# A quantised feed-forward stage whose middle transposes move from TensorE to the DMA engines

## The chip, the cores and the metric

One core of a Trainium2 chip runs the whole program. A time is the device time of one execution in microseconds (us); it is given as the median of several runs. One execution was also recorded by the hardware profiler, and the views below are of that one. The engines are TensorE (PE, with its weight loads as PEld), VectorE (DVE), ScalarE (ACT), GpSimd (POOL) and SyncE (SP, which here only issues DMAs); 16 DMA engines move data.

## What is computed

A two-layer block over 4 x 512 tokens of width 512. The stage that matters is the feed-forward of the first layer, with activations rounded to 8 bits and ternary weights:

```python
def _bitlinear(x, w):
    return jnp.einsum('bsd,od->bso', _act_quant(x), _weight_quant(w))
...
h = x * jax.lax.rsqrt(jnp.mean(x * x, axis=-1, keepdims=True) + EPS) * w_norm
gv = _bitlinear(h, w_gv)                 # 512 -> 4096
value, gate = jnp.split(gv, 2, axis=-1)
u = value * jax.nn.silu(gate)            # 2048 wide
out = _bitlinear(u, w_out)               # 2048 -> 512
return residual + out
```

`_act_quant` scales each token's row by 127 over its largest magnitude and rounds. So u of a token must be complete before any of it can be rounded, and the rounded u must be turned (features on partitions) before the second matmul.

## The kernel before

The program runs its stages one after the other with a barrier between them; `quantised_ffn` is the second. It works on 16 tiles of 128 tokens, with one instruction stream for each engine and semaphores between them; each engine executes its stream in order. Buffers of a tile are double, by q = s % 2 of tile s.

For tile s the work is this. VectorE makes h (line 720), GpSimd multiplies the weights of the norm in (518), VectorE takes the largest magnitude (724) and the scale (714 to 716), ScalarE rounds (`round_h`, 632), VectorE casts to `hq` (`finish_h`, 729), TensorE transposes it (`turn_h`, 541), ScalarE copies it to `hqT` (607). The wide matmul (`wide`, 551) has four chunks n of 512 columns, each with a gate and a value product of four matmuls; the two products of a chunk fill a pair of PSUM banks, and pairs alternate (n % 2). ScalarE takes the silu of the gate (616), VectorE multiplies the value in (`gate`, 735). When u is whole, VectorE takes its largest magnitude (740) and the scale, ScalarE scales and rounds it in two halves (`round_u`, 627), VectorE casts them to `uq` (`whole_u`, 746). TensorE transposes uq in 16 blocks into `psU`, two PSUM banks (`turn_u`, 561), ScalarE copies them in two halves to `uT` (`turned_u`, 621), TensorE multiplies by `w_out` (`narrow`, 570), 16 matmuls, and VectorE adds the result to X (`final`, 755).

The order on TensorE in step s is: wide chunks 0 and 1 of tile s, transposes of u of tile s - 1, wide chunks 2 and 3, transposes of h of tile s + 1, narrow of tile s - 1. On VectorE: `whole_u` of s - 1, h of s + 1, gates 0 and 1, scale of h, gate 2, `finish_h`, gate 3, reduction over u and its scale, `final` of s - 1. On ScalarE: silu 0 and 1, `turned_u`, silu 2, `round_h`, silu 3, `turned_h`, the residual's part, a piece of side work, `round_u`.

The side work serves a later stage. SP loads an array `whole` of 7440 KB in one DMA once `w_out` is ready (495); in 12 pieces ScalarE makes its upper half (640) and GpSimd its lower half (525), and SP stores both to DRAM (500), two DMAs of 310 KB a piece.

PSUM holds 8 banks: one for the transposed h, four for two wide pairs, two for `psU`, one for narrow's result. DMA transposes are used elsewhere in the program: line 1275 has eight that turn 128 tokens of 1024 bf16 in SBUF into SBUF, and lines 1290 and 1924 turn rows of the same size from DRAM.

Of the kernel before, what the change touches and what calls it, by code (L numbers as in the profile page):

```python
# [14 lines left out]
F32, BF16, I32, U32 = mybir.dt.float32, mybir.dt.bfloat16, mybir.dt.int32, mybir.dt.uint32  # L15
ALU, ACT, AX = mybir.AluOpType, mybir.ActivationFunctionType, mybir.AxisListType

P = 128
B, S, D = 4, 512, 512
CTX = 128  # L20
NT, TB = B * S // P, S // P
DC = D // P
HID = 4 * D
HC = HID // P
# [13 lines left out]
PIECES = 12  # L38
# [413 lines left out]
def quantised_ffn(nc, io, k):  # L452

    with ExitStack() as ctx:
        c = Scope(nc, ctx, "ffn")
# [5 lines left out]
        sg = c.sb("sg", [P, 2, D])  # L461
        u = c.sb("u", [P, 2, HID])
        uq = c.sb("uq", [P, 2, HID], BF16)
        uT = c.sb("uT", [P, 2, HC, P], BF16)
        res = c.sb("res", [P, 2, D])

        am, sc, fx = c.sb("am", [P, 2]), c.sb("sc", [P, 2]), c.sb("fx", [P, 2])
        am2, sc2, f2 = c.sb("am2", [P, 2]), c.sb("sc2", [P, 2]), c.sb("f2", [P, 2])
        back = c.sb("back", [P, 2])
        psT = c.ps("psT", [P, DC, P], BF16)  # L470
        psG = [c.ps(f"psG{i}", [P, D]) for i in range(4)]
        psU = c.ps("psU", [P, HC, P], BF16)
        psO = c.ps("psO", [P, D])
        s_vpe, s_rstd, s_ms, s_rms = c.sem("variance"), c.sem("rstd"), c.sem("mean_square"), c.sem("rms")
        s_norms, s_wout = c.sem("norms_made"), c.sem("w_out_made")
# [3 lines left out]
        s_gate_ps, s_val_ps = c.sem("gate_ps"), c.sem("value_ps")  # L479
        s_sg, s_u = c.sem("silu"), c.sem("u")  # L480
        s_sc2, s_mag, s_uq = c.sem("u_scale"), c.sem("u_rounded"), c.sem("uq")
        s_uT_ps, s_uT = c.sem("uT_ps"), c.sem("uT")
        s_o_ps, s_x = c.sem("out_ps"), c.sem("x_written")
        s_dve0, s_dve = c.sem("vector_order_before"), c.sem("vector_order")
        s_in, s_hi, s_lo, s_out = c.sem("pieces_loaded"), c.sem("pieces_hi"), c.sem("pieces_lo"), c.sem("pieces_stored")
# [2 lines left out]
        FIRST = 2  # L488
        block = ctx.enter_context(nc.Block())

        @block.sync
        def _(sp):

            sp.wait_ge(s_wout, 4)
            sp.dma_start(flat[:, PIECE:(PIECES + 1) * PIECE], io.whole).then_inc(s_in, 16)
            for i in range(PIECES):
                sp.wait_ge(s_lo, i + 1)
                at = 2 * PIECE * i
                for half, dram in enumerate((io.hi, io.lo)):
                    sp.dma_start(dram[:, i * PIECE:(i + 1) * PIECE],  # L500
                                 flat16[:, at + half * PIECE:at + (half + 1) * PIECE]).then_inc(s_out, 16)
            sp.wait_ge(s_out, 32 * PIECES)
# [32 lines left out]
        @block.tensor  # L535
        def _(pe):
            def turn_h(s, q):

                pe.wait_ge(s_hq, s + 1)
                for j in range(DC):  # L540
                    last = nc.tensor.transpose(psT[:, j, :], hq[:, q, j * P:(j + 1) * P], k.identb[:])
                last.then_inc(s_hqT_ps, 1)

            def wide(s, q, chunks):
                for n in chunks:
                    for half, ready, bank in ((1, s_gate_ps, 2 * (n % 2)), (0, s_val_ps, 2 * (n % 2) + 1)):

                        pe.wait_ge(s_sg if half else s_u, 4 * s + max(n - 1, 0))
                        at = half * HID + n * D
                        for j in range(DC):  # L550
                            last = nc.tensor.matmul(psG[bank][:], hqT[:, q, j, :], k.wgv[:, j, at:at + D],  # L551
                                                    start=(j == 0), stop=(j == DC - 1))
                        last.then_inc(ready, 1)

            def turn_u(s, q, first):
                if not first:
                    pe.wait_ge(s_uT, 2 * s)
                for j in range(HC):
                    if j % 8 == 0:
                        pe.wait_ge(s_uq, 2 * s + 1 + j // 8)  # L560
                    last = nc.tensor.transpose(psU[:, j, :], uq[:, q, j * P:(j + 1) * P], k.identb[:])
                last.then_inc(s_uT_ps, 1)

            def narrow(s, q, first):
                pe.wait_ge(s_wout, 4)
                pe.wait_ge(s_uT, 2 * s + 2)
                if not first:
                    pe.wait_ge(s_x, s)
                for j in range(HC):
                    last = nc.tensor.matmul(psO[:], uT[:, q, j, :], k.wout[:, j, :], start=(j == 0), stop=(j == HC - 1))  # L570
                last.then_inc(s_o_ps, 1)

            def step(s, q, first=False, second=False, more=True, last=False):
                if not last:
                    pe.wait_ge(s_hqT, s + 1)
                    wide(s, q, (0, 1))
                if not first:
                    turn_u(s - 1, 1 - q, second)
                if not last:
                    wide(s, q, (2, 3))  # L580
                if more and not last:
                    turn_h(s + 1, 1 - q)
                if not first:
                    narrow(s - 1, 1 - q, second)

            turn_h(0, 0)
            step(0, 0, first=True)
            step(1, 1, second=True)
            step(2, 0)
            with pe.Fori(1, NT // 2 - 1) as j:  # L590
                for q in (1, 0):
                    step(2 * j + 2 - q, q)
            step(NT - 1, 1, more=False)
            step(NT, 0, last=True)

        @block.scalar
        def _(act):
# [7 lines left out]
            def turned_h(s, q):  # L605
                act.wait_ge(s_hqT_ps, s + 1)
                act.activation(hqT[:, q], psT[:], ACT.Copy).then_inc(s_hqT, 1)  # L607

            def silu(s, q, chunks):
                for n in chunks:  # L610
                    act.wait_ge(s_gate_ps, 4 * s + n + 1)
                    if n >= 2:
                        act.wait_ge(s_u, 4 * s + n - 1)
                    else:
                        act.wait_ge(s_u, 4 * s)
                    act.activation(sg[:, n % 2, :], psG[2 * (n % 2)][:], ACT.Silu, scale=fx[:, q:q + 1]).then_inc(s_sg, 1)  # L616

            def turned_u(s, q):
                act.wait_ge(s_uT_ps, s + 1)
                for h in range(2):  # L620
                    act.activation(uT[:, q, h * 8:(h + 1) * 8, :], psU[:, h * 8:(h + 1) * 8, :], ACT.Copy).then_inc(s_uT, 1)

            def round_u(s, q):

# [5 lines left out]
            def round_h(s, q):  # L630
                act.wait_ge(s_hs, s + 1)
                act.activation(hw[:, q, :], hw[:, q, :], ACT.Identity, scale=sc[:, q:q + 1],
                               bias=k.round[:, 0:1]).then_inc(s_hm, 1)
# [9 lines left out]
            def step(s, q, first=False, second=False, more=True, last=False, piece=None, begin=False):  # L643
                if not last:
                    silu(s, q, (0, 1))
                if not first:
                    turned_u(s - 1, 1 - q)
                if not last:
                    silu(s, q, (2,))
                    if more:  # L650
                        round_h(s + 1, 1 - q)
                    silu(s, q, (3,))
                    if more:
                        turned_h(s + 1, 1 - q)
                if not first:
                    normed(s - 1, 1 - q, second)
                if piece is not None:
                    upper(piece, begin)
                if not last:
                    round_u(s, q)  # L660
# [19 lines left out]
        def _(dve):  # L680
# [37 lines left out]
            def normed_h(s, q):  # L718

                dve.tensor_scalar(hw[:, q, :], k.X[:, s, :], k.mv[:, s, 0:1], rms[:, bass.ds(s, 1)], ALU.subtract, ALU.mult).then_inc(s_ln, 1)  # L720
# [10 lines left out]
            def gate(s, q, chunks):  # L731
                for n in chunks:
                    dve.wait_ge(s_val_ps, 4 * s + n + 1)
                    dve.wait_ge(s_sg, 4 * s + n + 1)
                    dve.scalar_tensor_tensor(u[:, q, n * D:(n + 1) * D], psG[2 * (n % 2) + 1][:], fx[:, q:q + 1],  # L735
                                             sg[:, n % 2, :], ALU.mult, ALU.mult).then_inc(s_u, 1)

            def scale_u(s, q, link):
# [39 lines left out]
            def step(s, q, link, more, first=False):  # L778
                whole_u(s - 1, 1 - q)
                if more:  # L780
                    normed_h(s + 1, 1 - q)
                gate(s, q, (0, 1))
                if more:
                    prepare_h(s + 1, 1 - q, link)
                gate(s, q, (2,))
                if more:
                    finish_h(s + 1, 1 - q)
                gate(s, q, (3,))
                scale_u(s, q, link)
                final(s - 1, 1 - q, first)  # L790
# [11 lines left out]
            for t in range(TB):  # L802
                last = dve.bn_aggr(k.mv[:, t, :], k.st[:, t, :])
# [1402 lines left out]
```

## Time and profile before

| | us |
|---|---|
| median of 3 runs | 1245.35 (1243.71 to 1247.55) |
| profiled execution | 1243.12 |
| its span | 1241.5 |
| busy in the span: PE / DVE / ACT / POOL | 1004.9 / 670.0 / 600.0 / 638.9 |

The span runs from the first to the last record of the profiler. Busy shares are means over stages with different limits; the quantised stage lies from about 132 to 354 us, and a tile of it takes 12 us in steady state. An idle time in brackets stands before the instruction and names what ended it. Matmuls overlap, so the duration of one is longer than the distance from one to the next.

### The profile page before, as it was taken

The numbers are of one execution on the slowest core, as the hardware profiler recorded it, in microseconds if no ns is written. First come the engines' busy times: TensorE is split into PE (matmuls) and PEld (weight loads), VectorE is DVE, ScalarE is ACT, GpSimd is POOL, SyncE is SP. The second block draws the span as 40 slices with busy tenths as digits, with TensorE's granted clock in tenths as the row PEclk, the third lists the DMA queues.
The fourth block names the chain that finished last, engine by engine and source line by source line (L and its number), as shares of the span: only waits on it lengthen the run. The fifth ranks groups of instructions, "written<-read, shape, count | busy, mean of one in ns | idle before, by whom it ended". The sixth has DMA issues, their size and how long they took to land. (4 is left out here: it accounts for less than half of the span.)

```text
span 1241.5 us, 21303 instructions
## 1 busy us (share of the span) xinstructions
PE 1004.9 (81%) x7294; PEld 545.6 (44%) x7295; DVE 670.0 (54%) x1261; ACT 600.0 (48%) x1020; POOL 638.9 (51%) x647
## 2 busy tenths in 40 slices
PE   4660289999958988799999999979898999989910
PEld 2330144444424554555555555443344555545500
DVE  3999588888756976645665562346411111111125
ACT  1773468888746996766665656121201222212200
POOL 1100202333214996979687689633715360898255
PEclk9975599999966999889989999979989999989955
DMA  8303051111149920201020002432956573989258
GB/s 305 164 0 135 0 247 42 61 41 61 41 83 390 387 64 2 52 25 16 1 69 2 1 19 51 141 79 74 296 169 166 158 224 84 273 249 267 74 160 262
DMA packets 130776, 153.22 MB, mean 123 GB/s; under 512 B 82000, under 2 KB 87888, under 8 KB 129808
## 3 DMA queue, kind: packets, MB, share of 16 engines
q1 hardware_dynamic: 111040, 97.08, 25.5%
q0 software_dynamic: 12224, 42.74, 10.4%
q10 hardware_dynamic: 7440, 12.46, 2.8%
q8 instruction: 44, 0.72, 0.2%
q14 instruction: 28, 0.23, 0.1%
HBM read 81.71 MB, written 55.85 MB: 111 GB/s over the span
## 5 line engine op out<-in xcount | busy, mean ns | idle before, releaser
L1601 DVE TENSOR_REDUCE mid_mx<-mid_psM 128x1 f32<-128x512 f32 x256 | 168.1, 683 | 40.4 <-PE mid_psM L986 38.8
L1439 ACT ACTIVATE routed_place<-mid_psS 128x512 f32<-128x512 f32 x256 | 148.2, 600 | 63.8 <-PE mid_psS L997 62.7
L1301 POOL TENSOR_TENSOR routed_place<-routed_place 128x512 bf16<-128x512 f32 x161 | 169.3, 1080 | 6.1 <-ACT routed_place L1439 6.1
L1868 POOL TENSOR_TENSOR routed_place<-routed_place 128x3840 bf16<-128x3840 f32 (+1 forms) x22 | 107.3, 4888 | 35.1 <-DMA routed_place<-in_w2T 35.0
L551 PE MATMUL ffn_psG<-first_wgv,ffn_hqT 128*128 128x512 bf16 x512 | 118.2, 385 | 1.4 <-ACT ffn_hqT L607 1.4
L2073 DVE TENSOR_TENSOR moe_hT<-moe_psH,moe_hT 128x256 bf16<-128x256 f32 x40 | 17.0, 425 | 184.1 <-ACT moe_hT L2039 184.1
L986 PE MATMUL mid_psM<-mid_KT,routed_place 96*128 96x512 bf16 x256 | 105.2, 413 | 9.7 <-DVE mid_mx L1601 5.9
L997 PE MATMUL mid_psS<-routed_place,mid_KT 98*128 98x512 bf16 x256 | 101.3, 400 | 4.3 <-ACT routed_place L1439 3.5
L1973 PE MATMUL moe_psA<-routed_place,routed_xin 128*128 x480 | 84.6, 327 | 12.6 <-POOL routed_place L1870 5.8
L1993 PE MATMUL moe_psY<-routed_place,moe_hT 128*128 x360 | 88.6, 390 | 2.5 <-DVE moe_hT L2074 2.5
L2045 ACT ACTIVATE moe_y<-moe_psY 128x512 f32<-128x512 f32 x40 | 23.9, 597 | 136.7 <-PE moe_psY L1993 136.7
L1301 POOL TENSOR_TENSOR mid_E_lo<-routed_place 128x512 bf16<-128x512 f32 (+1 forms) x79 | 82.6, 1074 | 2.1 <-ACT routed_place L1439 2.1
L1973 PE MATMUL moe_psB<-routed_place,routed_xin 128*128 x480 | 81.7, 319 | 0.0
L1100 PE MATMUL mid_psW<-routed_place 128*128 128x512 bf16 x336 | 79.0, 386 | 3.2 <-DMA routed_place<-mid_rows 2.7
L551 PEld LDWEIGHTS ffn_psG<-first_wgv,ffn_hqT 128*128 128x128 bf16 x512 | 50.0, 99 | 60.2 <-issue 3.5
L518 POOL TENSOR_TENSOR ffn_hw<-ffn_hw,first_wnorm 128x512 f32<-128x512 f32 x16 | 20.3, 1273 | 99.2 <-DVE ffn_hw L720 99.2
L1973 PEld LDWEIGHTS moe_psA<-routed_place,routed_xin 128*128 128x128 bf16 x480 | 47.1, 99 | 51.2 <-issue 23.4
L570 PE MATMUL ffn_psO<-first_wout,ffn_uT 128*128 128x512 bf16 x256 | 60.1, 389 | 2.1 <-issue 2.1
L1973 PEld LDWEIGHTS moe_psB<-routed_place,routed_xin 128*128 128x128 bf16 x480 | 46.8, 98 | 25.2
L735 DVE SCALAR_TENSOR_TENSOR ffn_u<-ffn_psG,ffn_fx,ffn_sg 128x512 f32<-128x512 f32 x64 | 46.6, 748 | 19.8 <-ACT ffn_sg L616 16.4
L2113 POOL DMA_INDIRECT sum_g<-experts_out,kept_slot x32 | 34.1, 1064 | 44.3 <-PEq L2099 34.9
L1993 PEld LDWEIGHTS moe_psY<-routed_place,moe_hT 128*128 128x128 bf16 x360 | 35.2, 98 | 44.0 <-issue 4.6
(273 smaller groups left out, 2113.1 us busy)
## 6 DMA issues: line engine op xcount, KB each, us to landing
tokens_sorted<-mid_hT SPq DMA_DIRECT2D x12, 1024.0 KB, 13.3
experts_out<-moe_y ACTq DMA_DIRECT2D x40, 256.0 KB, 2.2
routed_place<-in_w1T POOLq DMA_DIRECT2D x12, 704.0 KB, 5.7
routed_place<-in_w3T POOLq DMA_DIRECT2D x12, 704.0 KB, 6.8
first_raw<-in_w_gvT SPq DMA_DIRECT2D x4, 2048.0 KB, 15.1
experts_out<-mid_hT SPq DMA_DIRECT2D x8, 1024.0 KB, 13.3
first_raw<-in_whole SPq DMA_DIRECT2D x1, 7440.0 KB, 20.5
routed_place<-in_w2T POOLq DMA_DIRECT2D x12, 512.0 KB, 7.7
```

The lines of the kernel that those rows point to most:

```text
L551: last = nc.tensor.matmul(psG[bank][:], hqT[:, q, j, :], k.wgv[:, j, at:at + D], start=(j == 0), stop=(j == DC - 1))
L570: last = nc.tensor.matmul(psO[:], uT[:, q, j, :], k.wout[:, j, :], start=(j == 0), stop=(j == HC - 1))
L735: dve.scalar_tensor_tensor(u[:, q, n * D:(n + 1) * D], psG[2 * (n % 2) + 1][:], fx[:, q:q + 1], sg[:, n % 2, :], ALU.mult, ALU.mult).then_ ...
L986: nc.tensor.matmul(psM[n % 2][:], QT[0:K3, G % 4, h, i * P:(i + 1) * P], KT[0:K3, b % 2, g, :], start=True, stop=True).then_inc(s_mx_ps, 1)
L997: nc.tensor.matmul(psS[q % 3][:], KT[0:KM, b % 2, G % GROUPS, j * P:(j + 1) * P], QT[0:KM, G % 4, h, :], start=True, stop=True).then_inc(s ...
L1100: last = nc.tensor.matmul(bank[:], SU[:, lo, at:at + P], tTh[:, b % 2, a, j, :], start=(n == 0), stop=(n == 3 * DC - 1))
L1301: pool.tensor_tensor(E_lo[n % 3][:, c0:c1], E[n % 3][:, c0:c1], E_hi[n % 3][:, c0:c1], ALU.subtract).then_inc(s_elp, 1)
L1439: act.activation(E[n % 3][:, j * CH:(j + 1) * CH], psS[q % 3][:], ACT.Exp, scale=HEAD_SCALE).then_inc(s_e, 1)
L1601: dve.tensor_reduce(mx[:, G % 2, h, i:i + 1], psM[n % 2][:], AX.X, ALU.max, negate=True).then_inc(s_mx, 1)
L1868: last = eng.tensor_tensor(r.wlo[:, slot, at], r.w[:, slot, at], r.whi[:, slot, at], ALU.subtract)
L1973: last = nc.tensor.matmul(out[:, 0:INTER], xT[:, q, a, j, :], halves(slot, at + j * INTER, INTER)[lo], start=(n == 0), stop=(n == 3 * DC - 1))
L1993: last = nc.tensor.matmul(out[:], hT[0:m, q, a, j, :], halves(slot, W2 + j * D, D)[lo][0:m], start=(n == 0), stop=(n == 3 * len(IC) - 1))
```

## The change

The 16 transposes of uq on TensorE and ScalarE's copies of them go. SP issues two DMA transposes for each tile instead, SBUF to SBUF, one for each half of uq, as soon as VectorE has made that half, and from the third tile on when narrow of two tiles ago is done. The stores of the side work stay on SP's stream and come behind the transposes of tile i + 3. The load of `whole` stays ahead of all. Narrow waits for both DMAs of its tile (16 counts each). The two banks of `psU` become a third pair for the wide products, and a chunk n waits for the pair of chunk n - 3 instead of chunk n - 2.

```diff
-        psG = [c.ps(f"psG{i}", [P, D]) for i in range(4)]
-        psU = c.ps("psU", [P, HC, P], BF16)
+        psG = [c.ps(f"psG{i}", [P, D]) for i in range(6)]
+        pair = lambda q, n: (n + q) % 3
...
             sp.wait_ge(s_wout, 4)
             sp.dma_start(flat[:, PIECE:(PIECES + 1) * PIECE], io.whole).then_inc(s_in, 16)
-            for i in range(PIECES):
+            for s in range(NT):
+                for h in range(2):
+                    sp.wait_ge(s_uq, 2 * s + 1 + h)
+                    if s >= 2:
+                        sp.wait_ge(s_o_ps, s - 1)
+                    sp.dma_start_transpose(uT[:, s % 2, h * 8:(h + 1) * 8, :],
+                                           uq[:, s % 2, h * 8 * P:(h + 1) * 8 * P]).then_inc(s_uT[s % 2], 16)
+                i = s - FIRST - 1
+                if not 0 <= i < PIECES:
+                    continue
                 sp.wait_ge(s_lo, i + 1)
...
-                        pe.wait_ge(s_sg if half else s_u, 4 * s + max(n - 1, 0))
+                        pe.wait_ge(s_sg if half else s_u, 4 * s + max(n - 2, 0))
...
-            def turn_u(s, q, first):
-                if not first:
-                    pe.wait_ge(s_uT, 2 * s)
-                for j in range(HC):
-                    if j % 8 == 0:
-                        pe.wait_ge(s_uq, 2 * s + 1 + j // 8)
-                    last = nc.tensor.transpose(psU[:, j, :], uq[:, q, j * P:(j + 1) * P], k.identb[:])
-                last.then_inc(s_uT_ps, 1)
...
-                pe.wait_ge(s_uT, 2 * s + 2)
+                pe.wait_ge(s_uT[q], 32 * use)
...
-                if not first:
-                    turn_u(s - 1, 1 - q, second)
...
-            def turned_u(s, q):
-                act.wait_ge(s_uT_ps, s + 1)
-                for h in range(2):
-                    act.activation(uT[:, q, h * 8:(h + 1) * 8, :], psU[:, h * 8:(h + 1) * 8, :], ACT.Copy).then_inc(s_uT, 1)
...
-                if not first:
-                    turned_u(s - 1, 1 - q)
```

## Rows read from the trace of the kernel before

**Rows 1.** Busy time by stretch, one tile: stretch, length, PE, PEld, DVE, ACT, POOL, clock, DMA, GB/s.

```profile
231.07:243.06 11.99, 11.64 (x70) 5.73 (x69) 10.23 (x19) 9.84 (x13) 3.86 (x3) 1.00 0.14 53
```

**Rows 2.** Groups of PE instructions, 195 to 327 us: count, busy, mean ns, idle before.

```profile
L551 PE MATMUL ffn_psG<-first_wgv,ffn_hqT 128*128 128x512 bf16 x352 | 79.6, 379 | 0.0
```

**Rows 3.** Timeline of one tile: start, length, engine, line, operation [idle before, what ended it].

```profile
231.07 2.29 DVE L740 TENSOR_REDUCE ffn_am<-ffn_u 128x1 f32<-128x2048 f32 x1
...
233.77 0.16 DVE L716 RECIPROCAL ffn_sc<-ffn_am 128x1 f32<-128x1 f32 x1
...
233.97 2.37 ACT L627 ACTIVATE ffn_u<-ffn_u,kept_round,ffn_sc 128x1024 f32<-128x1024 f32 x2
...
236.38 0.69 DVE L746 TENSOR_SCALAR ffn_uq<-ffn_u 128x1024 bf16<-128x1024 f32 x1 [0.44 <-ACT ffn_u L627]
...
237.28 1.06 PE L561 MATMUL ffn_psU<-kept_identb,ffn_uq 128*128 128x128 bf16 x16
...
238.18 3.62 PE L551 MATMUL ffn_psG<-first_wgv,ffn_hqT 128*128 128x512 bf16 x16
238.38 1.94 ACT L621 ACTIVATE ffn_uT<-ffn_psU 128x1024 bf16<-128x1024 bf16 x2 [0.88 <-PE ffn_psU L561]
238.91 0.69 DVE L724 TENSOR_REDUCE ffn_am<-ffn_hw 128x1 f32<-128x512 f32 x1
...
240.02 0.16 DVE L716 RECIPROCAL ffn_sc<-ffn_am 128x1 f32<-128x1 f32 x1
...
240.77 0.82 ACT L632 ACTIVATE ffn_hw<-ffn_hw,kept_round,ffn_sc 128x512 f32<-128x512 f32 x1
...
241.48 0.69 ACT L616 ACTIVATE ffn_sg<-ffn_psG,ffn_fx 128x512 f32<-128x512 f32 x1
241.66 0.42 DVE L729 TENSOR_SCALAR ffn_hq<-ffn_hw 128x512 bf16<-128x512 f32 x1
...
242.14 0.40 PE L541 MATMUL ffn_psT<-kept_identb,ffn_hq 128*128 128x128 bf16 x4 [0.34 <-DVE ffn_hq L729]
242.27 0.75 DVE L735 SCALAR_TENSOR_TENSOR ffn_u<-ffn_psG,ffn_fx,ffn_sg 128x512 f32<-128x512 f32 x1 [0.19 <-ACT ffn_sg L616]
...
242.37 3.62 PE L570 MATMUL ffn_psO<-first_wout,ffn_uT 128*128 128x512 bf16 x16
...
243.06 2.29 DVE L740 TENSOR_REDUCE ffn_am<-ffn_u 128x1 f32<-128x2048 f32 x1
```

**Rows 4.** DMA issues: queue, count, size each, median us from issue to landing.

```profile
first_raw<-in_whole SPq DMA_DIRECT2D x1, 7440.0 KB, 20.5
...
routed_place<-routed_xin SPq DMA_TRANSPOSE x8, 3.1
...
sim_bk<-in_b_k ACTq DMA_DIRECT2D x1, 0.5 KB, 11.2
```

**Rows 5.** Line 1275 alone: ns on SP's queue, least, median, most.

```profile
L1275 SPq DMA_TRANSPOSE routed_place<-routed_xin x8: 1237/1241/2104, 505.9 to 823.5; - x8
```

**Rows 6.** Timeline of the stage's first tiles.

```profile
163.47 1.29 DVE L746 TENSOR_SCALAR ffn_uq<-ffn_u 128x1024 bf16<-128x1024 f32 x2
163.58 0.34 SPq L495 DMA_DIRECT2D first_raw<-in_whole  x1
...
170.40 3.62 PE L570 MATMUL ffn_psO<-first_wout,ffn_uT 128*128 128x512 bf16 x16
...
183.09 2.29 DVE L740 TENSOR_REDUCE ffn_am<-ffn_u 128x1 f32<-128x2048 f32 x1
```

**Rows 7.** DMA issues from 926 to 927 us, behind SP's expert weights.

```profile
routed_xin<-tokens_sorted SPq DMA_TRANSPOSE x1, 8.6
```

**Rows 8.** Timeline of PE, the matmuls that read that transpose's result.

```profile
935.56 1.65 PE L1973 MATMUL moe_psA<-routed_place,routed_xin 128*128 x5 [3.06 <-DMA routed_xin<-tokens_sorted]
```

**Rows 9.** Timeline of the stage's last tile.

```profile
343.07 1.50 DVE L746 TENSOR_SCALAR ffn_uq<-ffn_u 128x1024 bf16<-128x1024 f32 x2
...
347.37 5.83 PE L570 MATMUL ffn_psO<-first_wout,ffn_uT 128*128 128x512 bf16 x16 [2.07 <-issue]
```

More of the change, by code:

```diff
@@ L481, in quantised_ffn @@
         s_sc2, s_mag, s_uq = c.sem("u_scale"), c.sem("u_rounded"), c.sem("uq")
-        s_uT_ps, s_uT = c.sem("uT_ps"), c.sem("uT")
+        s_uT = [c.sem(f"u_turned{i}") for i in range(2)]
         s_o_ps, s_x = c.sem("out_ps"), c.sem("x_written")
@@ L545, in wide @@
                 for n in chunks:
-                    for half, ready, bank in ((1, s_gate_ps, 2 * (n % 2)), (0, s_val_ps, 2 * (n % 2) + 1)):
-                        pe.wait_ge(s_sg if half else s_u, 4 * s + max(n - 1, 0))
+                    for half, ready, bank in ((1, s_gate_ps, 2 * pair(q, n)), (0, s_val_ps, 2 * pair(q, n) + 1)):
+                        pe.wait_ge(s_sg if half else s_u, 4 * s + max(n - 2, 0))
                         at = half * HID + n * D
@@ L553, in wide, with narrow @@
                         last.then_inc(ready, 1)
-            def turn_u(s, q, first):
-                if not first:
-                    pe.wait_ge(s_uT, 2 * s)
-                for j in range(HC):
-                    if j % 8 == 0:
-                        pe.wait_ge(s_uq, 2 * s + 1 + j // 8)
-                    last = nc.tensor.transpose(psU[:, j, :], uq[:, q, j * P:(j + 1) * P], k.identb[:])
-                last.then_inc(s_uT_ps, 1)
-            def narrow(s, q, first):
+            def narrow(s, q, first, use):
                 pe.wait_ge(s_wout, 4)
-                pe.wait_ge(s_uT, 2 * s + 2)
+                pe.wait_ge(s_uT[q], 32 * use)
                 if not first:
@@ L571, in narrow, with step @@
                 last.then_inc(s_o_ps, 1)
-            def step(s, q, first=False, second=False, more=True, last=False):
+            def step(s, q, use, first=False, second=False, more=True, last=False):
                 if not last:
@@ L583, in step @@
                 if not first:
-                    narrow(s - 1, 1 - q, second)
+                    narrow(s - 1, 1 - q, second, use)
             turn_h(0, 0)
-            step(0, 0, first=True)
-            step(1, 1, second=True)
-            step(2, 0)
+            step(0, 0, 0, first=True)
+            step(1, 1, 1, second=True)
+            step(2, 0, 1)
             with pe.Fori(1, NT // 2 - 1) as j:
                 for q in (1, 0):
-                    step(2 * j + 2 - q, q)
-            step(NT - 1, 1, more=False)
-            step(NT, 0, last=True)
+                    step(2 * j + 2 - q, q, j + 1)
+            step(NT - 1, 1, NT // 2, more=False)
+            step(NT, 0, NT // 2, last=True)
         @block.scalar
@@ L615, in silu @@
                         act.wait_ge(s_u, 4 * s)
-                    act.activation(sg[:, n % 2, :], psG[2 * (n % 2)][:], ACT.Silu, scale=fx[:, q:q + 1]).then_inc(s_sg, 1)
-            def turned_u(s, q):
-                act.wait_ge(s_uT_ps, s + 1)
-                for h in range(2):
-                    act.activation(uT[:, q, h * 8:(h + 1) * 8, :], psU[:, h * 8:(h + 1) * 8, :], ACT.Copy).then_inc(s_uT, 1)
+                    act.activation(sg[:, n % 2, :], psG[2 * pair(q, n)][:], ACT.Silu, scale=fx[:, q:q + 1]).then_inc(s_sg, 1)
             def round_u(s, q):
@@ L734, in gate @@
                     dve.wait_ge(s_sg, 4 * s + n + 1)
-                    dve.scalar_tensor_tensor(u[:, q, n * D:(n + 1) * D], psG[2 * (n % 2) + 1][:], fx[:, q:q + 1],
+                    dve.scalar_tensor_tensor(u[:, q, n * D:(n + 1) * D], psG[2 * pair(q, n) + 1][:], fx[:, q:q + 1],
                                              sg[:, n % 2, :], ALU.mult, ALU.mult).then_inc(s_u, 1)
```

## The prediction

> **What bounds the kernel now.** The change touches only the quantised stage, so I first ask what sets the pace of one token tile there. The table of busy times over one tile's stretch, from one reduction over u to the next, is read first: 11.99 us, TensorE busy 11.64 of them at the full granted clock, VectorE 10.23, ScalarE 9.84, DMA engines at 0.14 [rows 1]. So TensorE is nearly full, with two other engines close behind; a change that frees 1 us of TensorE can run into them at once. The groups of instructions over eleven such tiles come next: the 352 wide matmuls (line 551) had 0.0 us of idle time before them [rows 2]. So nothing waits for a PSUM pair in steady state.
>
> Third, the timeline of one tile [rows 3]; the reader should follow two rings through it. Ring A is today's: the 16 transposes of uq on TensorE (237.28), ScalarE's copy of them (238.38, 1.94 long), a silu, `round_h` (240.77), `finish_h` (241.66), the transposes of h (242.14, TensorE's only idle time, 0.34, for VectorE's `hq`), narrow (242.37), the next tile's first two wide chunks, and the transposes again: 12.0 us. Ring B has no TensorE work in it: reduction over u (231.07), `round_u` on ScalarE (233.97), second half of uq (236.38), the new h and its weighting on GpSimd, reduction over h (238.91), its scale (240.02), `round_h`, the last silu (241.48), the last gate (242.27), the next reduction (243.06).
>
> **The change in steady state.** It removes 16 transposes from TensorE: 238.18 - 237.28 = 0.90 us a tile. It removes 1.94 us of ScalarE copies, and with them ring A. Subtracting only these would make a tile 12.0 - 0.90 = 11.1 us. But ring B is left, and it is what is late next. Worked out from the starts in [rows 3]: reduction to `round_u` 2.90; to the second half of uq 2.41; through the new h and GpSimd to the reduction over h 2.53; to the reciprocal of its scale 1.11; reciprocal to ScalarE 0.20 (as 233.77 to 233.97); `round_h` to the last silu 0.71; silu to gate 0.79; gate to the next reduction 0.79. The sum is 11.44. In today's trace ScalarE reached `round_h` only at 240.77, 0.55 after the scale allowed it, held by the copy; this is the 0.55 that goes. A tile becomes 11.44 instead of 12.0 us: 0.56 saved, 13 times (tiles 3 to 15), 7.3 us. TensorE then waits longer ahead of the transposes of h, 0.34 + (0.90 - 0.56) = 0.68 us; that costs nothing more. Bounds: 0.90 a tile if ring B had air that I do not see (11.7 us in all), 0.2 if a hand-over takes longer in the new order (2.6). I take 0.56, since each term is a start-to-start distance of one row pair.
>
> The third pair of banks: since line 551 waits for nothing now [rows 2], I cost it at nothing. The wide chunks 2 and 3 come 0.90 earlier, and the older gates are done by then in the same timeline, so two pairs would nearly do as well.
>
> **The transposes, per tile.** Each is 128 x 1024 bf16 from SBUF to SBUF. The trace has eight of that shape and kind (line 1275): 1.24 us to issue on SP's queue, 3.1 us from issue to landing [rows 4, 5]. The second half of uq is done at 236.38 + 0.69 = 237.07; the first half's issue holds the queue until about 237.2, so the second lands at 240.3. Narrow will want it 9.15 after the reduction for `round_h` (the first five terms of ring B), then 0.89, 0.48 and 0.23 later, as from 240.77 to 242.37: at 231.07 + 10.75 = 241.8. So 1.5 us of cover remain: a landing of up to 4.6 us costs nothing, and each us beyond may cost 13. The two stores of a piece are now issued behind the transposes and some 5 us later; nobody waits for them before the end of the block.
>
> [...] The trace shows eight 128 x 128 blocks landing 3.1 us after issue [rows 4], and 16 TensorE transposes in 1.06 us [rows 3]. [...]
>
> **The first tile.** SP's program sends the 7440 KB load of `whole` first, at 163.58, as soon as `w_out` is cut [rows 6]. It takes 20.5 us [rows 4] and lands at 184.1. The first uq is written from 163.47 on (1.29 us for both halves), so its two transposes are issued at about 164.2 and 165.4, on the same queue, right behind that load. What becomes of a transfer behind a large one? On ScalarE's queue a load of 0.5 KB, issued right behind the 1024 KB of `ctxT`, took 11.2 us [rows 4]. A transpose issued behind SP's expert weights took 8.6 us, not 3.1, and TensorE stood 3.06 us waiting for it [rows 7, 8]. So I take it that the queue works in order. The first transposes are then done soon after 184.1: two of 256 KB at the load's own rate (7440 KB in 20.5 us) need 1.4 us; a transpose on an empty queue lands 3.1 - 1.24 = 1.9 after its issue is over. I take 1.9, so 186.0, and as bounds 185.5 and 187.2.
>
> TensorE issues in order. `narrow(0)` waits for both halves, and all of tile 2's wide chunks are queued behind it; VectorE's `final(0)` waits for narrow, and behind that stand uq and the next h. So the stage stands still from about 169.5 (narrow's 170.40 less the 0.90) until narrow starts at about 186.3 [rows 6]. TensorE has been idle for 17 us then. Sixteen narrow matmuls took 5.83 us after an idle time at the end of the stage, against 3.62 in steady state [rows 3, 9]: I take 5.83. From there: `final` and the first half of uq, taken as 0.69 each like the second half [rows 3]; then from the second half of uq to the next reduction, 6.13 (ring B's 11.44 less its first two terms, 5.31). The reduction of tile 2 starts at 186.3 + 5.83 + 1.38 + 6.13 = 199.6. Today it starts at 183.09 [rows 6]. The stage is 16.5 us late there.
>
> **The last tile** has nothing beside it. Today uq (from 343.07, 1.50 long) to narrow at 347.37 [rows 9]. With the DMA the second issue comes at about 345.1, the landing at 348.2 and narrow at 348.4: 1.0 us lost, between 0.8 and 1.5 with the clock.
>
> **Sum:** + 16.5 - 7.3 + 1.0 = + 10.2 us. The profiled execution took 1243.1 us, a span of 1241.5 and 1.6 around it; it would become 1253.3. Its time lies 2.2 under the median of the three runs (1245.35), so the forecast for the median is 1255.5. All later stages start as much later and are unchanged.
>
> **Rivals.** (1) The first transposes are not held by the load, because the transpose has a path of its own or the queue shares the engines between its transfers. Place: tile 0 alone. They would land at about 168.5 to 170, when TensorE reaches narrow anyway; the change gains 0.56 in 15 tiles less 1.0 at the end, 7.4 us, giving 1238. The case decides at a landing of about 176 us: earlier, the change gains, later it loses. For it: no row has a transpose behind one single large load. Against it: the 8.6 and the 11.2 us [rows 4, 7]. Chance 0.12.
> (2) The transposes become the bound in each tile. Two follow each other, with stores behind them, and landing could go from 3.1 towards the 8.6 of [rows 7]. At 8.6 each tile would take 8.6 - 4.6 = 4.0 us above 11.44: 13 x 3.44 + 16.5 + 1.0 = + 62, giving 1307. Against it: in steady state nothing else is on the queue when they are issued. [...] Chance 0.06.
> (3) TensorE's floor is reached: ring B is shorter in the new order, and a tile takes 12.0 - 0.90 - 0.34 = 10.8, saving 1.2. Then 16.5 - 15.6 + 1.0 = + 2, giving 1247, or the stall is some us shorter with the same outcome. Chance 0.08.
>
> **How the numbers follow.** The forecast has 0.74: slower, by the stall of tile 0, which outweighs the gain of all tiles. With its bounds (landing 185.5 to 187.2, gain 0.90 to 0.2 a tile, end 0.8 to 1.5): 16.0 - 11.7 + 0.8 = + 5 to 17.7 - 2.6 + 1.5 = + 17, that is 1250 to 1262. The range goes lower for (3), and 1 us up for the spread of the runs: 1247 to 1263. A measurement of this kernel tells a change of 0.3%, 3.7 us, from none. Slower than that: 0.74 + 0.06; within: 0.08; faster: 0.12.
>
> **What would show it.** In the profile of the changed kernel: TensorE idle for some 17 us before line 570's first matmuls, put down to DMA or to nothing, with the first two transposes landing about 21 us after issue; the starts of the reduction over u (line 740 now) 11.4 us apart from tile 2 on; TensorE waiting for `hq` 0.6 to 0.9 us a tile; later transposes at 3 to 3.5 us; the final narrow 1 us later after uq than now. I am wrong if the first transposes land before 176, or if narrow waits for a DMA in each tile, or if the tiles stay at 12.0 us. A granted clock under 1.00 in steady state, because TensorE now has longer gaps, would also break the sum.

## The result and the profile after

The changed kernel took 1252.3 us (median of 7 runs, 1247.8 to 1254.9), the kernel before 1243.7 us on the same chip (7 runs, 1240.4 to 1247.6). The ratio is 1.0065, with a 95% interval of 1.0045 to 1.0085: 8 us slower, between 5.6 and 10.6. The forecast was slower by 10.2 us, 1255.5 from the earlier median of three runs. The profiled execution took 1249.6 us, its span is 1248.0.

The loss is where it was expected. First the stage's first tiles in the timeline of the changed kernel, to be read against [rows 6]:

```profile
162.00 1.29 DVE L737 TENSOR_SCALAR ffn_uq<-ffn_u 128x1024 bf16<-128x1024 f32 x2
162.12 0.34 SPq L495 DMA_DIRECT2D first_raw<-in_whole  x1
...
185.63 5.55 PE L570 MATMUL ffn_psO<-first_wout,ffn_uT 128*128 128x512 bf16 x16 [17.26 <-DMA ffn_uT<-ffn_uq]
...
198.92 2.29 DVE L731 TENSOR_REDUCE ffn_am<-ffn_u 128x1 f32<-128x2048 f32 x1
```

TensorE stands 17.26 us in front of narrow of tile 0, and the wait ends with the DMA of uT. The busy table of three stretches shows the granted clock as well (columns as in [rows 1]):

```profile
172.00:185.00 13.00, 0.00 (x0) 0.00 (x0) 0.00 (x0) 1.98 (x2) 0.00 (x0) 0.50 0.98 333
185.63:189.60 3.97, 3.97 (x10) 1.48 (x11) 0.00 (x0) 0.00 (x0) 0.00 (x0) 0.50 0.00 0
198.21:201.70 3.49, 3.49 (x20) 1.60 (x18) 3.35 (x5) 2.42 (x3) 0.00 (x0) 1.00 0.00 0
```

For 13 us no engine computes but for 2 us of ScalarE, while the DMA engines are at 0.98. TensorE comes out of it at a granted clock of 0.50, which it has had since 166 us, and has 1.00 again by the next narrow: the 16 matmuls of this narrow take 5.55 us instead of 3.62.

In the DMA issues (columns as in [rows 4]) the load is a little slower than before, and the 32 transposes land in 2.8 us in the median; line 501 alone gives 2.7 to 21.9.

```profile
first_raw<-in_whole SPq DMA_DIRECT2D x1, 7440.0 KB, 21.4
ffn_uT<-ffn_uq SPq DMA_TRANSPOSE x32, 2.8
```

One tile of the timeline in steady state, against [rows 3]:

```profile
233.18 2.29 DVE L731 TENSOR_REDUCE ffn_am<-ffn_u 128x1 f32<-128x2048 f32 x1
...
236.18 2.35 ACT L620 ACTIVATE ffn_u<-ffn_u,kept_round,ffn_sc 128x1024 f32<-128x1024 f32 x2
...
238.56 0.69 DVE L737 TENSOR_SCALAR ffn_uq<-ffn_u 128x1024 bf16<-128x1024 f32 x1 [0.44 <-ACT ffn_u L620]
...
241.10 0.69 DVE L715 TENSOR_REDUCE ffn_am<-ffn_hw 128x1 f32<-128x512 f32 x1
...
242.40 0.81 ACT L625 ACTIVATE ffn_hw<-ffn_hw,kept_round,ffn_sc 128x512 f32<-128x512 f32 x1 [1.24 <-DVE ffn_sc L707]
...
243.12 0.67 ACT L614 ACTIVATE ffn_sg<-ffn_psG,ffn_fx 128x512 f32<-128x512 f32 x1
...
243.73 0.40 PE L550 MATMUL ffn_psT<-kept_identb,ffn_hq 128*128 128x128 bf16 x4 [0.74 <-DVE ffn_hq L720]
...
243.89 0.75 DVE L726 SCALAR_TENSOR_TENSOR ffn_u<-ffn_psG,ffn_fx,ffn_sg 128x512 f32<-128x512 f32 x1 [0.22 <-ACT ffn_sg L614]
...
244.67 2.29 DVE L731 TENSOR_REDUCE ffn_am<-ffn_u 128x1 f32<-128x2048 f32 x1
```

This tile takes 11.49 us; from tile 2 to tile 14 they take 11.43 in the mean, (336.03 - 198.92) / 12. `round_h` now waits for its scale (1.24 us, for VectorE's reciprocal) and no more for a copy; TensorE waits 0.7 us for hq. The stage's end, against [rows 9]:

```profile
346.67 2.29 DVE L731 TENSOR_REDUCE ffn_am<-ffn_u 128x1 f32<-128x2048 f32 x1
...
351.17 1.50 DVE L737 TENSOR_SCALAR ffn_uq<-ffn_u 128x1024 bf16<-128x1024 f32 x2
...
356.10 3.57 PE L570 MATMUL ffn_psO<-first_wout,ffn_uT 128*128 128x512 bf16 x8 [6.81 <-DMA ffn_uT<-ffn_uq]
...
361.79 0.75 DVE L746 SCALAR_TENSOR_TENSOR kept_X<-ffn_psO,ffn_f,ffn_res 128x512 f32<-128x512 f32 x1 [8.27 <-PE ffn_psO L570]
```

The stage can be added up from the reductions over u. Before they start at 156.55 (tile 0), 183.09 (tile 2) and 338.57 (tile 15), and the last `final` at 353.24; after at 155.09, 198.92, 346.67 and 361.79.

| stretch | before | after | difference | forecast |
|---|---|---|---|---|
| tile 0 to tile 2 | 26.54 | 43.83 | + 17.3 | + 16.5 |
| tile 2 to tile 15 | 155.48 | 147.75 | - 7.7 | - 7.3 |
| tile 15 to the last `final` | 14.67 | 15.12 | + 0.5 | + 1.0 |
| sum | 196.69 | 206.70 | + 10.0 | + 10.2 |

The two spans differ by only 6.5 us: in this execution the work ahead of tile 0's reduction was 1.5 us shorter (155.09 against 156.55) and the stages behind 2.1 us. The change touches none of the stages behind; from the last `final` to the end of the span it takes 886.2 to 889.6 us over all eleven traces of this case, so 2.1 us is within their spread.

### The profile page after: what moved, and what is told of

The parts are those of the page before. It is cut to its first block and busy times, and to the rows that moved or that the text cites. A ratio compares the mean times of both kernels' runs of the same rounds, so it can differ in the third digit from the quotient of the medians.

```text
span 1248.0 us, 20686 instructions
## 1 busy us (share of the span) xinstructions
PE 980.1 (79%) x6950; PEld 528.9 (42%) x7039; DVE 671.0 (54%) x1261; ACT 571.8 (46%) x988; POOL 641.1 (51%) x647
## 3 DMA queue, kind: packets, MB, share of 16 engines
q1 hardware_dynamic: 144832, 105.47, 28.6%
q10 hardware_dynamic: 7440, 12.46, 2.8%
## 5 line engine op out<-in xcount | busy, mean ns | idle before, releaser
L560 PE MATMUL ffn_psG<-first_wgv,ffn_hqT 128*128 128x512 bf16 x496 | 113.7, 382 | 5.4 <-DVE ffn_u L726 2.4
L1984 PE MATMUL moe_psY<-routed_place,moe_hT 128*128 (+1 forms) x340 | 83.4, 388 | 3.7 <-DVE moe_hT L2065 2.5
L1091 PE MATMUL mid_psW<-routed_place 128*128 128x512 bf16 x314 | 74.1, 385 | 5.1 <-POOL routed_place L1292 3.3
L614 ACT ACTIVATE ffn_sg<-ffn_psG,ffn_fx 128x512 f32<-128x512 f32 x64 | 41.8, 675 | 38.4 <-PE ffn_psG L560 35.4
L1006 PEld LDWEIGHTS mid_psO<-mid_V,routed_place 128*128 128x128 bf16 x768 | 42.3, 99 | 26.6 <-issue 5.5
## 6 DMA issues: line engine op xcount, KB each, us to landing
first_raw<-in_whole SPq DMA_DIRECT2D x1, 7440.0 KB, 21.4
```

The source lines that it names most:

```text
L1091: last = nc.tensor.matmul(bank[:], SU[:, lo, at:at + P], tTh[:, b % 2, a, j, :], start=(n == 0), stop=(n == 3 * DC - 1))
L1984: last = nc.tensor.matmul(out[:], hT[0:m, q, a, j, :], halves(slot, W2 + j * D, D)[lo][0:m], start=(n == 0), stop=(n == 3 * len(IC) - 1))
```

## The experiments

My theory after the result had two parts. Tile 0's transposes stand in SP's queue behind the 7440 KB load. In steady state ring B, which has no TensorE work, sets the pace. The rivals: for the first, that the DMA engines are full and the queue does not matter, or that the first transpose is slow whatever is ahead of it; for the second, that TensorE or the transposes set the pace.

**The load on ScalarE's queue.** Issued at the same moment, so that SP's queue is empty for tile 0's transposes.

```diff
-            sp.wait_ge(s_wout, 4)
-            sp.dma_start(flat[:, PIECE:(PIECES + 1) * PIECE], io.whole).then_inc(s_in, 16)
...
                     silu(s, q, (0, 1))
+                if second:
+                    act.wait_ge(s_wout, 4)
+                    act.dma_start(flat[:, PIECE:(PIECES + 1) * PIECE], io.whole).then_inc(s_in, 16)
```

> The changed kernel with one edit: the 7440 KB load is issued on ScalarE's queue, at the same moment, so that SP's queue holds nothing ahead of tile 0's transposes. My theory (the queue works in order, the engines would have had room): tile 0's transposes land 3 to 6 us after issue, TensorE no longer stands 17.3 us before narrow of tile 0, and the kernel is 7 us faster than the kernel before (ratio 0.994), 17 us faster than the changed one. Rival (it is the DMA engines that are full: the load is 144 packets in all, 59.5 KB each, and an engine alternates between queues packet by packet): tile 0's transposes still land some 20 us after issue, and the time is that of the changed kernel (ratio 1.0065).

1251.9 us, ratio 1.0064 (1.0042 to 1.0086): nothing gained. The wait in front of narrow stays, in the timeline:

```profile
186.46 5.87 PE L568 MATMUL ffn_psO<-first_wout,ffn_uT 128*128 128x512 bf16 x16 [16.96 <-DMA ffn_uT<-ffn_uq]
```

So the queue alone doesn't explain the cost. The DMA view from 170 to 182 us shows why (queue: packets, MB, share of 16 engines):

```profile
q10 hardware_dynamic: 83, 4.94, 100.6%
q1 hardware_dynamic: 83, 0.02, 0.8%
```

In 12 us the load's queue moved 83 packets, 4.94 MB, and SP's queue also 83 packets, 0.02 MB. Equal counts are what one packet from each queue in turn gives. A packet of the load is 59.5 KB, a whole row of a partition (4.94 MB / 83), and the load is 128 of them and 16 small ones: in the kernel before, its queue moved 144 packets from 163.5 to 184 us, 16 of them under 512 bytes. A transpose is 1056 packets of 248 bytes: SP's queue moved 144832 packets and 105.47 MB in the changed kernel, 111040 and 97.08 in the kernel before, so 33792 and 8.39 MB more for 32 transposes. Shared evenly, that is 66 packets for each of the 16 engines. In the changed kernel itself, the view from 170 to 182 us has only packets of the load:

```profile
q1 hardware_dynamic: 80, 4.76, 97.3%
```

So both happen: on one queue the transposes stand behind the load, and on two they advance one small packet for each big one, 83 to 83. On their own queue they land 21.6 and 20.4 us after issue.

**Short runs.** The same load on ScalarE's queue in two transfers of every other 496 bytes; ScalarE's first use waits for both. The edit is shown against the run above.

```diff
-                    act.dma_start(flat[:, PIECE:(PIECES + 1) * PIECE], io.whole).then_inc(s_in, 16)
+                    runs = lambda a: a.rearrange("p (n t r) -> p n t r", t=2, r=124)
+                    for t in range(2):
+                        act.dma_start(runs(flat[:, PIECE:(PIECES + 1) * PIECE])[:, :, t, :],
+                                      runs(io.whole)[:, :, t, :]).then_inc(s_in, 16)
```

> The whole load on ScalarE's queue again, but in two transfers of every other 496 bytes, so that a packet of it is 496 bytes and no longer 59.5 KB. If the engines alternate packet by packet between queues: tile 0's two transposes (66 packets for an engine each) pass 132 short packets and land 4 to 8 us after issue, and narrow of tile 0 no longer waits, or some us. If what counts is that the load holds the engines until it is done: the transposes land only when it does, 20 us or more after issue. The load itself may take longer with short runs, and then ScalarE's first use of it waits; the total time is no verdict here.

From 160 to 164 us both transposes of tile 0 are issued:

```profile
first_raw<-in_whole ACTq DMA_DIRECT2D x2, 3720.0 KB, 23.8
ffn_uT<-ffn_uq SPq DMA_TRANSPOSE x2, 7.6
```

The 7.6 us are the median of the two, 7.0 and 8.1, and they land long before the load does. From 166 to 170 us, where both queues have work, the load's moved 1650 packets and SP's 1637: nearly equal counts again, now with packets of 0.5 KB and a quarter of a KB. From 162 to 172 us SP's queue moved 2112 packets, which is both transposes whole, 132 for each of the 16 engines. Narrow of tile 0 still starts only at 177.82, but no longer for a DMA. Issuing two transfers of that many short runs held ScalarE's own stream, as its timeline shows:

```profile
161.77 13.62 ACTq L641 DMA_DIRECT2D first_raw<-in_whole  x2
...
175.49 0.69 ACT L612 ACTIVATE ffn_sg<-ffn_psG,ffn_fx 128x512 f32<-128x512 f32 x1 [14.34 <-issue]
```

The silu of tile 1's chunk 2 waited 14.34 us, against 2.99 in the changed kernel, so it came 11 us late, and hq and narrow behind it. This is a single run, 1247.4 us, and its time decides nothing. Its counts support the turn by packets, and it is no cure: a new wait took the old one's place.

**The load in pieces.** Twelve DMAs of 620 KB on SP's queue, each behind the transposes of its tile; ScalarE waits for each piece.

```diff
-            sp.dma_start(flat[:, PIECE:(PIECES + 1) * PIECE], io.whole).then_inc(s_in, 16)
...
+                if s < PIECES:
+                    sp.dma_start(flat[:, PIECE * (s + 1):PIECE * (s + 2)],
+                                 io.whole[:, PIECE * s:PIECE * (s + 1)]).then_inc(s_in[s % 2], 16)
```

> The changed kernel with the load cut into its 12 pieces of 620 KB, each issued on SP's queue behind the transposes of its tile, two tiles ahead of its use. Both theories on the stall (queue order, full engines) expect it to be gone here: tile 0's narrow starts some 1 us earlier than in the kernel before, tiles 11.45 us apart, ratio to the kernel before 0.994 (7.4 us faster: 0.57 in 15 tiles less 1.0 at the end). If something else than the load held tile 0 (a first transpose that is slow by itself, a cold path), the 17.3 us stay and the ratio is 1.006.

1235.5 us, ratio 0.9929 (0.9903 to 0.9955). Narrow of tile 0 starts at 168.60, all 32 transposes land in 2.8 to 2.9 us, and the tiles are 11.42 apart:

```profile
168.60 5.87 PE L573 MATMUL ffn_psO<-first_wout,ffn_uT 128*128 128x512 bf16 x16
...
182.20 2.29 DVE L733 TENSOR_REDUCE ffn_am<-ffn_u 128x1 f32<-128x2048 f32 x1
```

The first transpose is not slow by itself. Narrow of tile 0 still takes 5.87 us: TensorE has stood idle twice just before, 2.44 us for a gate of tile 1 and 2.26 for hq, and the granted clock is 0.50 from 167 to 173 us. So tiles 1 and 2 gain nothing here, 26.68 us from tile 0's reduction to tile 2's against 26.54 before: the first of the two stretches is 1.0 us shorter (13.62), the second 1.1 longer (13.06).

**The pieces in the kernel before.** The same, behind uq of each tile.

> The kernel before with the load in 12 pieces, each issued on SP's queue once uq of its tile is made. It separates what the pieces give by themselves from what the DMA transposes give. Theory: nothing waited for the load in the kernel before, so the time is the same, ratio 1.000 within 0.2%. Rival (shorter loads speed something else up): ratio under 0.998, and the gain of the transposes is smaller by as much.

1243.1 us, ratio 1.0004 (0.9988 to 1.0020). The pieces give nothing by themselves; the gain of the run above belongs to the transposes.

**The load behind tile 0.** One load on SP's queue, after tile 0's two transposes.

```diff
-            sp.wait_ge(s_wout, 4)
-            sp.dma_start(flat[:, PIECE:(PIECES + 1) * PIECE], io.whole).then_inc(s_in, 16)
...
+                if s == 0:
+                    sp.wait_ge(s_wout, 4)
+                    sp.dma_start(flat[:, PIECE:(PIECES + 1) * PIECE], io.whole).then_inc(s_in, 16)
```

> The changed kernel with the whole load issued on SP's queue right behind tile 0's two transposes instead of ahead of them. Queue order or full engines: tile 0 is free, but tile 1's transposes, issued some 9 us after the load, now wait for its end (about 186); narrow of tile 1, due at about 180, starts at about 187 to 188, a stall of 7 to 8 us, and the kernel takes about the time of the kernel before (ratio 0.998 to 1.002). If only the first transposes of the stage are slow, whatever is ahead of them: no gain against the changed kernel. If a single large load ahead does not matter: ratio 0.994.

1246.4 us, ratio 1.0031 (1.0011 to 1.0051), a little above what I expected. Tile 0 is free (narrow at 169.73) and tile 1 pays, in the timeline:

```profile
188.53 1.24 ACT L634 ACTIVATE first_raw<-first_raw 128x1240 bf16<-128x1240 f32 x1 [4.28 <-DMA first_raw<-in_whole]
...
190.57 1.86 PE L571 MATMUL ffn_psO<-first_wout,ffn_uT 128*128 128x512 bf16 x4 [7.65 <-issue]
```

The 7.65 us are the stall that was expected, put down to "issue" here, but the second transpose of tile 1 lands at 190.5, 11.9 us after its issue, and narrow starts 0.1 later. Narrow's start at 190.57 is 2.6 us later than the 188 I had put at the latest, since the load is issued only at 167.02, behind both transposes' issues, and lands 21.5 later. The loss goes with the load, not with the first tile.

**Two pairs of banks.** The third pair is taken back, and two banks stay empty.

```diff
-        psG = [c.ps(f"psG{i}", [P, D]) for i in range(6)]
-        pair = lambda q, n: (n + q) % 3
+        psG = [c.ps(f"psG{i}", [P, D]) for i in range(4)]
+        pair = lambda q, n: n % 2
...
-                        pe.wait_ge(s_sg if half else s_u, 4 * s + max(n - 2, 0))
+                        pe.wait_ge(s_sg if half else s_u, 4 * s + max(n - 1, 0))
```

> The changed kernel with two pairs of banks for the wide products instead of three (two banks stay unused). My theory: the third pair does nothing, since the wide matmuls waited for no bank; tiles stay 11.45 us apart and the time is that of the changed kernel (ratio to the kernel before 1.0065, within 0.2%). Rival (the third pair is what lets chunks 2 and 3 follow at once): tiles become 11.6 to 12.0 us apart, 2 to 7 us more.

1253.2 us, ratio 1.0081 (1.0055 to 1.0107), not to be told from the changed kernel; tiles 11.43 apart. The waits from 210 to 330 us have a new entry, and the wait for hq is smaller than the 6.7 us that the same list gives the changed kernel:

```profile
PE ffn_psT L550 <- DVE ffn_hq L720: 5.9, 11, 0.5
PEld ffn_psG L560 <- DVE ffn_u L726: 4.5, 10, 0.5
```

The weight loads (PEld) now wait 0.45 us a tile for a pair. They run ahead of the matmuls (a tile's first wide load starts at 236.38, its first wide matmul at 236.60), so little of it reaches these: the wide matmuls of a tile span 7.20 us instead of 7.07, and the wait for hq is 0.54 instead of 0.67. The 0.13 us come out of time that TensorE would have waited anyway.

**Ring B, shortened.** The load in pieces, and VectorE makes the new h between the two halves of uq instead of behind them.

```diff
-                whole_u(s - 1, 1 - q)
+                whole_u(s - 1, 1 - q, (0,))
                 if more:
                     normed_h(s + 1, 1 - q)
+                whole_u(s - 1, 1 - q, (1,))
```

> The changed kernel with the load in pieces, and VectorE makes the new h between the two halves of uq instead of behind both, in a gap of 0.44 us that it has there. Theory (ring B, without TensorE, sets the pace of 11.45 us): the new h and its reduction come 0.45 us earlier, tiles are 10.95 to 11.05 us apart, 5 to 6 us less than with the pieces alone, ratio to the kernel before 0.988. Rival (the pace is set elsewhere: TensorE's own work, a landing transpose, or ScalarE): tiles stay 11.45 us apart and the ratio stays 0.993.

1226.7 us, ratio 0.9863 (0.9832 to 0.9894): faster than both kernels, 15 us under the 1241.7 of the kernel before that was run beside it. One tile in the timeline, then in the busy table:

```profile
226.04 2.29 DVE L733 TENSOR_REDUCE ffn_am<-ffn_u 128x1 f32<-128x2048 f32 x1
...
230.21 0.69 DVE L740 TENSOR_SCALAR ffn_uq<-ffn_u 128x1024 bf16<-128x1024 f32 x1
230.82 0.54 DVE L713 TENSOR_SCALAR ffn_hw<-kept_X,kept_mv,ffn_rms 128x512 f32 x1
...
231.34 0.69 DVE L740 TENSOR_SCALAR ffn_uq<-ffn_u 128x1024 bf16<-128x1024 f32 x1
...
233.31 0.68 DVE L717 TENSOR_REDUCE ffn_am<-ffn_hw 128x1 f32<-128x512 f32 x1
```

```profile
226.04:236.88 10.84, 10.70 (x53) 4.83 (x53) 10.24 (x19) 8.12 (x12) 4.54 (x3) 1.00 0.60 170
```

From uq's second half to the reduction over h it is 1.97 us, not 2.54, and a tile takes 10.84. I had expected 10.95 to 11.05, since I counted only VectorE's idle gap. TensorE is busy 10.70 of it, so it is close to its own limit now.

**The same move in the kernel before.**

> The kernel before with the same move of the new h between the halves of uq, and nothing else. Theory (ring A, through TensorE's transposes of uq and ScalarE's copy, set the pace of 12.0 us): tiles stay 12.0 us apart, ratio 1.000 within 0.2%. Rival (the same ring B was the bound already): tiles become 11.5 to 11.6 us apart, ratio 0.995.

1241.9 us, ratio 1.0001 (0.9987 to 1.0016). Two reductions over u in the timeline:

```profile
219.20 2.29 DVE L740 TENSOR_REDUCE ffn_am<-ffn_u 128x1 f32<-128x2048 f32 x1
...
231.19 2.29 DVE L740 TENSOR_REDUCE ffn_am<-ffn_u 128x1 f32<-128x2048 f32 x1
```

They are 11.99 us apart. Ring B was not the bound before, and is after: the pair of runs shows both. That it was ring A before, as I had drawn it, is argued from the rows of one tile; no run tests it.

**Two pairs in the fastest version.** The edits of the two-pair run and of the shortened ring together.

> The version with the load in pieces and the early h, with two pairs of banks instead of three. With two pairs alone (and ring B as the bound) the profile has a bubble of 0.45 us a tile before chunk 2, taken out of TensorE's wait for hq. Theory (the third pair is worth something only where TensorE sets the pace): here TensorE has under 0.1 us to spare, so part of the bubble shows, tiles are 11.0 to 11.2 us apart instead of 10.84, and tile 1 costs 1.7 us more: 3 to 6 us more than with three pairs, ratio to the kernel before 0.989 to 0.991. Rival (the third pair does nothing at all): 10.84, ratio 0.986.

1232.1 us (7 runs, 1225.6 to 1239.4), ratio 0.9901 (0.9868 to 0.9934), which overlaps that of three pairs. In the profile tiles are 10.84 apart as with three, and from tile 0's reduction to tile 2's it takes 26.20 us, less than the 26.64 with three: narrow of tile 0 takes 3.62 us here instead of 5.99. TensorE stands idle here too, 2.13 and 2.43 us, and the granted clock falls to 0.50 too, but from 164 to 170 us instead of 167 to 173. So the slow stretch falls on twelve wide matmuls of tile 1 (5.16 us) and is over when narrow starts at 171.13. My expectation of a bubble was wrong: the 0.45 us that it started from were the weight loads' and not the matmuls', and with the earlier h no wait for a pair is left. Whether the runs' 5 us are more than their spread stays open; no row of the stage shows them.

## Why the prediction was right, and where it was not

The likeliest case came: the first tile's loss outweighs what all tiles gain. The two large terms have about the size that they were given, the third half of it. That the stage's sum, + 10.0, comes so close to + 10.2 is in part luck: the terms miss by + 0.8, - 0.4 and - 0.5, and that cancels.

- **Steady state.** The sum of ring B was 11.44 us; the tiles took 11.43. The gain is 7.7 and not 7.3 us, since tile 15, with no next h to make, saved 0.91 (10.64 instead of 11.55). The two moves of the new h show that it is this ring: 10.84 with ring B shortened, 11.99 in the kernel before. The forecast wait of TensorE for hq, 0.68, was 0.67 in the mean.
- **The first tile.** + 17.3 instead of + 16.5: the load took 21.4 us, not 20.5; from narrow to the next reduction it is 13.3 us (185.63 to 198.92), as forecast. The mechanism was only half told. "I take it that the queue works in order" fits what SP's queue shows, where no packet of a transpose moved among the load's 80. Taken as the whole cause it would mean that the transposes are free on a queue without the load, as I expected of the first experiment. The run with the load on ScalarE's queue denies it: with packets of 59.5 KB on another queue the transposes landed 21.6 and 20.4 us after issue. The row of the 11.2 us could not tell the two apart, as SP's queue moved four loads of 1024 KB at the same time (4.13 MB in the first 20 us, beside 1.94 on ScalarE's). What freed the transposes was a load cut into pieces issued behind them (landings of 2.8 to 2.9 us), or one of short packets (7.0 and 8.1).
- **SP's stream.** I had the second transpose issued at 165.4. Issuing is held as well: the first issue, at 162.72, takes 10.36 us and the second, at 173.14, takes 10.27, against 1.25 in the median. So they land 21.9 and 12.4 us after their issues. No cost of this shows here, as SP's next work, the transposes of tile 1, comes only behind narrow of tile 0.
- **The end.** + 0.5 instead of + 1.0, under the bounds of 0.8 to 1.5. From uq to narrow it takes 4.93 us instead of 4.30, so 0.6 more, since a transpose lands in 2.8 us and not 3.1. The rest isn't the change's: narrow's matmuls took 5.69 (356.10 to 361.79) instead of the 5.87 before, and in the other kernels with DMA transposes this stretch varies from 5.7 to 6.5.
- **The transposes.** They were taken at 3.1 us from issue to landing; eight blocks landed together in 2.8 us, the median of 32.
- **The third pair** was costed at nothing, and the total agrees. The reason given was not right: the older gates are not all done when chunk 2 comes, so with two pairs the weight loads wait 0.45 us a tile and the matmuls lose 0.13, which ring B hides. The 0.0 of [rows 2] could not show it, as it is idle time of the matmuls; with two pairs the wide matmuls have 0.0 there too. For tile 1 the third pair is worth 1.7 us (13.62 from reduction to reduction against 15.33 with two), which the stall then swallows.
- **The baseline.** Of the 3.2 us between 1255.5 and 1252.3, 1.6 are that the median of the kernel before is 1243.7 over seven runs, not 1245.35. The other 1.6 are within the spread of the runs.

## What to carry to other kernels

Before a DMA with a due time is put on a queue, look up what else the DMA engines do at its first use, not only in steady state: here one load of 7440 KB with whole rows as packets (59.5 KB) let two 256 KB transposes land only 22 to 23 us after the first was issued, on the same queue and on another, and cost more than thirteen tiles gained (17.3 us against 7.7). Cutting that load into pieces that are issued behind what is urgent cost nothing in either kernel (ratio 1.0004 in the kernel before) and turned the loss of 0.65% into a gain of 0.7%. When work is taken off the busiest engine, add up the ring of the engines that remain from start-to-start distances; here the next ring was only 0.56 us shorter, and one move in it gave as much again.

## What the runs showed that was not expected

- The DMA engines moved as many packets from one queue as from the other, though the packets differed 240 times in size (59.5 KB and 248 bytes): 83 from each in 12 us, 4.94 MB from one and 0.02 MB from the other; with short packets on both, 1650 and 1637 in 4 us.
- The transposes behind the load held the issuing stream too: 10.36 and 10.27 us for an issue instead of 1.25, and 18.36 us for one issue with the load on the other queue. Two loads of many short runs held ScalarE's stream for 13.62 us.
- The same slow clock came at another place. In the version with the early h TensorE has two idle times of 2.1 to 2.4 us at the start of the stage, and the granted clock is 0.50 for some 6 us from the second on, with three pairs and with two. With three these fall on narrow of tile 0 (5.99 us), with two on the wide products of tile 1, and narrow takes 3.62; over the two tiles it is 26.64 against 26.20 us.
